# Second cross attention of a two-layer decoder: value products in two query halves, two tiles behind the scores

## The edit

The value products of a tile are made in two halves of 256 queries, each behind one half tile of scores, and stand two tiles behind the scores in place of one. TensorE's order in a tile becomes E0 M0 E1, first half of the products, E2 M1 E3, second half. The exponentials have 12 slots in all windows. There are two running maxima, used in turn, and their turning between windows is put between the E bursts of the next window's first tile: the first M burst of the new pair waits for the first half of the reduction alone. The sums of a pair are copied to a staging tile and stored by DMA over the queries that are no longer needed, so that the separate tiles for the heads go.

```diff
+    HALF = BANK // 2
+    BEHIND = 2
-    E_RING, M_RING, P_RING = 3, 2, 6
+    E_RING, M_RING, P_RING = 3, 2, 12
...
-        heads = [outer.sb(f"heads{g}", [P, T]) for g in range(G)]
...
-            run_max = ph.sb("run_max", [P, GH, BANK])
+            run_max = [ph.sb(f"run_max{b}", [P, GH, BANK]) for b in range(2)]
+            head_sums = ph.sb("head_sums", [P, BANK])
...
-                    def weigh(e, a, s, loads, start, stop):
+                    def weigh(a, s, loads, part, start, stop):
...
+                        cut = slice(0, BANK) if start else slice(part * HALF, (part + 1) * HALF)
                         for j in range(GH):
-                            last = nc.tensor.matmul(ps_o[j * ROWS:j * ROWS + VC, :],
+                            last = nc.tensor.matmul(ps_o[j * ROWS:j * ROWS + VC, cut],
                                                     value_tile[s][:, j * VC:(j + 1) * VC],
-                                                    prob_slot(e, s, j), start=start, stop=stop,
+                                                    prob_slot(s, j)[:, cut], start=start, stop=stop,
                                                     skip_group_check=True)
...
-                        a = er * UNROLL + (e * KT + s - 1)
+                        a = er * UNROLL + (e * KT + s - BEHIND)
...
+                            if e is not None:
+                                exp_scores(e, er, s, 0)
                             if turning:
                                 turn_maxima(window - 1, 0)
+                            elif m is not None:
+                                max_scores(m, mr, s, 0)
+                            if e is not None:
+                                exp_scores(e, er, s, 1)
+                                weigh_before(e, er, s, 0)
+                                exp_scores(e, er, s, 2)
+                            if turning:
                                 turn_maxima(window - 1, 1)
+                            elif m is not None:
+                                max_scores(m, mr, s, 1)
+                            if e is not None:
+                                exp_scores(e, er, s, 3)
+                                weigh_before(e, er, s, 1)
+                            if turning:
+                                if m is not None:
+                                    pe.wait_ge(max_found, 2 * window - 1)
+                                    max_scores(m, mr, s, 0)
+                                pe.wait_ge(max_found, 2 * window)
                                 nc.tensor.transpose(ps_m[1][:, 0, 0:P], neg_max[:, :], consts["ident"][:, :])\
                                     .then_inc(max_turned, 1)
                                 if m is not None:
                                     pe.wait_ge(max_split, window)
+                                    max_scores(m, mr, s, 1)
-                            for half in range(2):
-                                if e is not None:
-                                    exp_scores(e, er, s, 2 * half)
-                                    exp_scores(e, er, s, 2 * half + 1)
-                                if m is not None:
-                                    max_scores(m, mr, s, half)
-                                if e is not None and half == (1 if e == PAIRS - 1 else 0):
-                                    weigh_before(e, er, s)
...
+                    def store_heads(p):
+                        pool.wait_ge(heads_kept, p + 1)
+                        pool.dma_start(q_heads[p // 2][:, p % 2 * BANK:(p % 2 + 1) * BANK].bitcast(F32),
+                                       head_sums[:, :]).then_inc(heads_stored, 16)
```

More of the change, by code:

```diff
@@ L1484, in cross_attention_1 @@
             value_tile = [ph.sb(f"value_tile{s}", [P, GH * VC]) for s in range(UNROLL)]
-            probs = [ph.sb(f"probs{r}", [P, BANK]) for r in range(P_RING)]
+            probs = [ph.sb(f"probs{r}", [P, BANK]) for r in range(P_RING - 2)]
             max_hi = ph.sb("max_hi", [GH * 4, P], F32R)
@@ L1507, in cross_attention_1 @@
             heads_kept = ph.sem("heads_kept")
+            heads_stored = ph.sem("heads_stored")
             def wait(engine, sem, count):
@@ L1521, in max_slot @@
                 return banks[:, 2 * n:2 * n + 2, :]
-            WIDE_E, WIDE_P = 6, 12
+            WIDE_E = 6
             def score_bank(e, s, j):
@@ L1528, in score_bank, with prob_slot @@
                 return ps_e[n] if n < E_RING else ps_m[(n - E_RING) // 2][:, (n - E_RING) % 2, :]
-            def prob_slot(e, s, j):
-                n = (GH * s + j) % (WIDE_P if e == PAIRS - 1 else P_RING)
-                if n < P_RING:
+            def prob_slot(s, j):
+                n = (GH * s + j) % P_RING
+                if n < P_RING - 2:
                     return probs[n][:, :]
-                if n < P_RING + GH:
-                    return run_max[:, n - P_RING, :]
-                return xn_t[:, (n - P_RING - GH) * BANK:(n - P_RING - GH + 1) * BANK]
+                return xn_t[:, (n - P_RING + 2) * BANK:(n - P_RING + 3) * BANK]
             def ring(e, r, n, narrow, wide):
@@ L1600, in place_maxima @@
                                     part[j * 4:(j + 1) * 4, :].bitcast(F32)).then_inc(max_placed, 16)
-                    for w in range(1, PAIRS + 1):
-                        place_maxima(w - 1)
+                    def store_heads(p):
+                        pool.wait_ge(heads_kept, p + 1)
+                        pool.dma_start(q_heads[p // 2][:, p % 2 * BANK:(p % 2 + 1) * BANK].bitcast(F32),
+                                       head_sums[:, :]).then_inc(heads_stored, 16)
+                    for w in range(1, PAIRS + 2):
+                        if w <= PAIRS:
+                            place_maxima(w - 1)
+                        if w >= 2:
+                            store_heads(w - 2)
@@ L1605, in _ @@
+                    pool.wait_ge(heads_stored, PAIRS * 16)
                 @block.tensor
                 def _(pe):
-                    def weigh(e, a, s, loads, start, stop):
-                        pe.wait_ge(exp_done, a * GH + GH)
-                        pe.wait_ge(value_loaded[s], loads * 16)
+                    def weigh(a, s, loads, part, start, stop):
+                        if part == 0:
+                            pe.wait_ge(exp_done, a * GH + GH)
+                            pe.wait_ge(value_loaded[s], loads * 16)
+                        elif start:
+                            return
+                        cut = slice(0, BANK) if start else slice(part * HALF, (part + 1) * HALF)
@@ L1615, in weigh, with weigh_before @@
                                                     skip_group_check=True)
-                        last.then_inc(pv_done, 1)
-                    def weigh_before(e, er, s):
-                        a = er * UNROLL + (e * KT + s - 1)
-                        r = er + e * ROUNDS + (1 if s else 0)
+                        if part or start:
+                            last.then_inc(pv_done, 1)
+                    def weigh_before(e, er, s, part):
+                        a = er * UNROLL + (e * KT + s - BEHIND)
+                        r = er + e * ROUNDS + (1 if s >= BEHIND else 0)
@@ L1622, in weigh_before @@
                         if not isinstance(a, int):
-                            weigh(e, a, (s - 1) % UNROLL, r, False, False)
+                            weigh(a, (s - BEHIND) % UNROLL, r, part, False, False)
                         elif a >= 0:
-                            if a % KT == 0 and a:
+                            if a % KT == 0 and a and part == 0:
                                 pe.wait_ge(heads_kept, a // KT)
-                            weigh(a // KT, a, (s - 1) % UNROLL, r, a % KT == 0, a % KT == KT - 1)
+                            weigh(a, (s - BEHIND) % UNROLL, r, part, a % KT == 0, a % KT == KT - 1)
@@ L1651, in turn_maxima @@
                                 last = nc.tensor.transpose(ps_m[half][:, j, i * P:(i + 1) * P],
-                                                           run_max[:, LATER[half] + j, i * P:(i + 1) * P],
+                                                           run_max[p % 2][:, LATER[half] + j, i * P:(i + 1) * P],
                                                            consts["ident"][:, :])
@@ L1662, in step @@
                             turning = s == 0 and isinstance(mr, int) and mr == 0 and 0 < window <= PAIRS
+                            if e is not None:
+                                exp_scores(e, er, s, 0)
                             if turning:
-                                if e is not None:
-                                    exp_scores(e, er, s, 0)
                                 turn_maxima(window - 1, 0)
-                                if e is not None:
-                                    exp_scores(e, er, s, 1)
-                                turn_maxima(window - 1, 1)
-                                if e is not None:
```

(70 more changed lines are left out.)

## What the kernel has to compute

```python
q = query @ Wq.T                      # query: layernorm(x), 1024 x 128
k = key @ Wk.T                        # key, value: ctx_1024, 6404 x 128
v = value @ Wv.T
scale = emb_dim ** (-0.5)
scores = jnp.einsum('bhsd,bhtd->bhst', q * scale, k)
weights = jax.nn.softmax(scores, axis=-1)
heads = jnp.einsum('bhst,bhtd->bhsd', weights, v)
out = heads.transpose(0, 2, 1, 3).reshape(b, -1, emb_dim)
return out @ Wo.T
```

## Where the time went without the edit

| what | value |
|---|---|
| median of 3 runs | 2435.49 us (2434.74 to 2452.38) |
| profiled execution: its time, its span | 2422.53 us, 2420.8 us |
| PE busy | 2073.1 us (86%) |
| DVE busy | 1777.8 us (73%) |
| ACT busy | 1472.2 us (61%) |
| second cross attention, first to last E scores | 1170.9 to 2351.7 us |
| mean granted clock of TensorE, whole span | 0.897 |
| the same from 1200 to 2200 us, in twenty stretches of 50 us | 0.906, from 0.50 to 1.00 |

### Its profile

One profiled execution on the slowest core, in us unless ns is written; L12 is line 12 of the kernel. 1 busy time (PEld: TensorE's weight loads), 2 busy tenths in 40 slices (PEclk: granted clock), 3 DMA queues, 4 the chain that ended last, 5 costly groups with the idle time before them and its releaser, 6 DMA issues. The chain is left out here.

```text
span 2420.8 us, 45469 instructions
## 1 busy us (share of the span) xinstructions
PE 2073.1 (86%) x12458; PEld 1154.3 (48%) x12458; DVE 1777.8 (73%) x2358; ACT 1472.2 (61%) x2828; POOL 35.3 (1%) x73
## 2 busy tenths in 40 slices
PE   7999999989999996966888988888888888888773
PEld 5888888866998785622222222222222222222111
DVE  6888888856665554899788577886888888887007
ACT  5777777746664321600376466775777777677894
POOL 0000000000000000000000000000000000000000
PEclk9999999999999897955598578996999999899895
DMA  4000000000000102111121111221222222121110
GB/s 133 7 7 6 6 6 3 4 3 1 0 0 1 49 25 54 48 29 29 34 52 50 35 47 46 54 54 40 54 53 54 55 52 54 48 54 48 36 37 24
DMA packets 192534, 84.50 MB, mean 35 GB/s; under 512 B 75669, under 2 KB 188698, under 8 KB 192218
## 3 DMA queue, kind: packets, MB, share of 16 engines
q1 hardware_dynamic: 190426, 83.59, 12.9%
q0 software_dynamic: 2048, 0.14, 0.1%
HBM read 21.98 MB, written 0.52 MB: 9 GB/s over the span
## 5 line engine op out<-in xcount | busy, mean ns | idle before, releaser
L1758 DVE TENSOR_TENSOR ca1s_run_max<-ca1s_banks,ca1s_run_max 128x1024 f32<-128x1024 f32 x800 | 960.1, 1224 | 178.1 <-PE ca1s_banks L1641 160.2
L1711 ACT ACTIVATE ca1s_probs<-ca1s_banks 128x512 f32<-128x512 f32 x1530 | 794.2, 612 | 477.4 <-PE ca1s_banks L1633 475.2
L1633 PE MATMUL ca1s_banks<-ca_q_heads,ca1s_key_tile 32*128 32x512 f32 x1632 | 509.4, 514 | 158.6 <-ACT ca1s_probs L1711 158.6
L1633 PEld LDWEIGHTS ca1s_banks<-ca_q_heads,ca1s_key_tile 32*128 32x128 f32 x1632 | 203.8, 198 | 718.7 <-ACT ca1s_probs L1711 586.1
L1641 PE MATMUL ca1s_banks<-ca_q_heads,ca1s_max_key_tile 32*128 32x512 f32 x1632 | 467.5, 573 | 52.8 <-DVE ca1s_run_max L1758 35.4
L1612 PE MATMUL ca1s_banks<-ca1s_probs,ca1s_value_tile 128*9 128x512 f32 x3060 | 457.7, 661 | 15.0 <-ACT ca1s_probs L1711 7.7
L1641 PEld LDWEIGHTS ca1s_banks<-ca_q_heads,ca1s_max_key_tile 32*128 32x128 f32 x1632 | 173.5, 208 | 112.5 <-DVE ca1s_run_max L1758 66.7
L400 ACT ACTIVATE sa_turned_hi<-sa_ps_turn 128x512 fp32r<-128x512 f32 x256 | 139.3, 596 | 121.6 <-PE sa_ps_turn L281 121.5
L434 DVE TENSOR_REDUCE sa_neg_max<-sa_ps_scores 128x1 f32<-128x1024 f32 x128 | 155.7, 1217 | 45.8 <-PE sa_ps_scores L271 45.8
L492 DVE TENSOR_TENSOR sa_turned_lo<-sa_ps_turn,sa_turned_hi 128x512 fp32r<-128x512 f32 x256 | 163.8, 682 | 2.2 <-ACT sa_turned_hi L400 2.2
L362 ACT ACTIVATE sa_probs<-sa_ps_scores,sa_neg_max 128x1024 f32<-128x1024 f32 x128 | 142.9, 1116 | 4.8 <-DVE sa_neg_max L434 4.8
(11 more groups left out here) (366 smaller groups left out, 2368.6 us busy)
## 6 DMA issues: line engine op xcount, KB each, us to landing
ca1s_max_key_tile<-ca1s_keys SPq DMA_DIRECT2D x408, 64.0 KB, 1.8
ca1s_key_tile<-ca1s_keys SPq DMA_DIRECT2D x408, 64.0 KB, 1.8
ca1s_value_tile<-ca1s_values SPq DMA_DIRECT2D x408, 18.0 KB, 1.7
ca1k_ctx<-in_ctx_t SPq DMA_DIRECT2D x17, 192.0 KB, 2.4
early_ctx_t<-in_ctx_t SPq DMA_DIRECT2D x1, 3202.0 KB, 12.1
sa_w<-in_w_heads SPq DMA_DIRECT2D x16, 192.0 KB, 2.4
moe_w_in<-in_w_moe_in SPq DMA_DIRECT2D x8, 352.0 KB, 3.5
moe_w_down<-in_w_moe_down SPq DMA_DIRECT2D x8, 192.0 KB, 2.4
```

What stands on the lines that cost most here:

```text
L1633: nc.tensor.matmul(score_bank(e, s, j), key_tile[s][j * ROWS:(j + 1) * ROWS, :], queries(e, j), start=True, stop=True).then_inc(e_ready, 1)
L1711: nc.scalar.activation(prob_slot(e, s, j), score_bank(e, s, j), ACT.Exp, scale=scale)\
L1758: nc.vector.tensor_tensor(run, max_slot(m, s, half), run, ALU.max)\
```

## Timing with the edit

The edit cost 4.2% of the run time.

The changed kernel takes 2544.02 us (median of 4 executions, 2537.52 to 2555.4) against 2443.93 us for the kernel before (4 executions, 2434.74 to 2534.7). The ratio is 1.0424, with a 95% interval of 1.0365 to 1.0482: slower, where 2332 us were forecast. Executions of one kernel differ with the mean clock that TensorE is granted; the comparisons leave disturbed ones out, and where the executions of an experiment fall into two groups both are given.

What follows compares the result with a forecast made beforehand. With the TensorE-ScalarE alternation gone, VectorE was to bound full-clock tiles at about 2.5 us and TensorE half-clock tiles at 3.5 us; savings of 72 and 28 us, 100 us in all, gave 2332 us, between 2290 and 2410.

Steps and rivals of the forecast that it cites:

- That ring is gone: Seven windows, full clock: products and exponentials alternating between TensorE and ScalarE close the 2.74 us tile; two tiles behind ends this.
- The sum: Seven windows: 300 tiles at 0.24 us (72 us) plus 55 at 0.5 us (28 us), 100 us saved in all.
- 0.24 us a tile: Seven windows at full clock: saving per tile, from about 2.74 us to VectorE's about 2.5 us, 72 us over 300 tiles.
- VectorE's bound at 2.5 us: Seven windows at full clock: VectorE's two maxima bound the tile at about 2.5 us, TensorE needing about 2.1 us.
- The last window stays ScalarE's: Last window of the second cross attention: ScalarE remains its bound; no saving or loss was put on it.
- forecast of 3.5 us at the half clock: Seven windows at half clock: TensorE is the bound, a tile falls from 4.0 to an estimated 3.5 us.
- The strongest way to a slower kernel: Seven windows: denser bursts or shorter gaps keep the clock at half, 1250 us for 1045, kernel 2640 us; slower 0.07.
- The 55 tiles: Seven windows: some 55 tiles put at half clock from the mean clock of 0.906, saving 0.5 us each, 28 us.
- "a few" us at the end: End of the kernel: storing the last heads costs a few microseconds.

## Afterwards

### Why the prediction was wrong

**Main cause.** The change put a new wait on the path, in the queue that loads the tiles. The value products now stand two tiles behind the scores, and there are three value buffers, so a buffer comes free a tile later. SyncE issues each value load ahead of the next tile's key loads and waits in place for that buffer; so the keys go out only after the second half of the products, and TensorE waited 186.7 us for them in the seven windows that run scores and maxima together. With nothing changed but the value loads issued one tile later, that wait was 0.6 us, the seven windows took 862.0 us in place of 1106.0, and the kernel 2214.24 us in place of 2544.02, some 8% under the kernel before (ratio 0.9171). With the products back to one tile behind, and all else as changed, the wait was 0.9 us and the kernel took 2230 to 2235 us in two executions and 2285 to 2286 us in two. Each of the two edits alone takes the wait away.

The trace's queue rows show the mechanism: value load at 1901.40, 0.15 us after the products' end, then the loads of the two key tiles (for the maxima and for the scores) at 1902.09 and 1902.78, then scores at 1904.68. The Trainium skill (Perfetto Trace Analysis, section DMA Instruction — HWDGE (DVE, Sync)) draws the semaphore wait of such a DMA in the issuing sequencer, ahead of the descriptors, and says that the DMA engines of this chip don't wait on semaphores themselves. The trace agrees: the loads behind the waiting one go out about 0.7 us apart after it, though the keys' own buffers had long been free (by the program they wait only for the scores and maxima of three tiles back).

**"That ring is gone": right, and not enough.** I said that the products two tiles behind would find their exponentials done, and they do: TensorE's 154.3 us of waits for ScalarE at the scores fell to 27.5 us. The step that failed was to count only TensorE, ScalarE and VectorE as able to close the period after that. The sum had no term for the loads, though the timeline that I read has their issue rows, and the change left the value buffers at three while the distance grew by a tile. Nor was the second tile needed against the ring: with the products one tile behind, and halves, order and twelve slots as changed, TensorE waited 2.7 us for ScalarE at the scores and a tile took 2.25 us just as well.

**"0.24 us a tile", at full clock: right in sign once the loads are out of the way, and too small.** I put VectorE's bound at 2.5 us. With the value loads one tile later it was busy 50.00 of 50 us, one maximum started 1.13 us after the other, and the tile took 2.25 us: 0.45 us less than before, on average over 50 us. The duration of one instruction (1.22 us) was longer than its distance to the next. The seven windows then took 201.2 us less than in the kernel before (862.0 for 1063.2), twice the 100 us of the sum; part of that is the mean granted clock in them, 0.96 for 0.90.

**"The last window stays ScalarE's": wrong, and the larger share.** 67.5 us of the 114.9 us between the two profiled executions lie there. At the opening TensorE waited twice for late keys (0.44 and 1.37 us); around the end of the second wait the granted clock fell to 0.50, and it stayed there for the 176 us that were left. At that clock TensorE needs 3.38 us a tile and was busy throughout. I had taken the forecast of 3.5 us at the half clock for windows with maxima, and not asked what halves cost where ScalarE needs only 1.92 us. The Trainium skill (TensorE: Matmul & The Clock Gate, HAM oscillation — how this bites in real kernels) tells of a kernel whose DMA waits in every tile bring the clock down again and again. The trace agrees on the fall, behind a wait of 1.37 us; on the stay it goes further, since TensorE was then busy 175.89 of 176.00 us and the clock did not come back.

That the late keys are needed for this loss is shown: with the keys in time in all pairs, and the products still in halves, the last window ran at 1.00 from its start to its end and took 109.4 us, and the four executions lie between 2208.78 and 2217.36 us. Why the clock stayed down is open. The halved products alone don't hold it: with the value loads later in the last pair alone the same opening (waits of 0.43 and 1.22 us) brought the clock to 0.50, and after 16 us with the same scores and halves it was back at 1.00. That window took 117.1 us. Two executions of that kernel took 2475 us and two 2548 to 2550 us, and the slower two have no trace. With whole products in the last pair and the keys late, the clock went up and down (0.80 and 0.86 over two stretches of 50 us) and the kernel took 46 us less than the changed one.

**The half clock in the seven windows.** The strongest way to a slower kernel that I gave, half clock throughout from denser bursts, did not happen in the changed kernel: the mean clock from 1200 to 2200 us rose from 0.91 to 0.94. It is not out of reach: with the products whole everywhere and the keys late, in one execution, the mean clock over the seven windows was 0.62 and they took 1382.8 us, for a cause that stays open. The 55 tiles that I put at the half clock were some 49 by the figures I used (a mean of 0.906 is 188 of 1000 us at the half clock, at 4.0 us a tile, over 1045 us), 3 us of the sum. The price at half clock, 3.5 us a tile, was near: with the value loads later a tile at half clock took 3.40 us, from 1800.47 to 1803.87:

```profile
1800.47 0.79 PE L1679 MATMUL ca1s_banks<-ca_q_heads,ca1s_key_tile 32*128 32x512 f32 x1
...
1803.87 0.79 PE L1679 MATMUL ca1s_banks<-ca_q_heads,ca1s_key_tile 32*128 32x512 f32 x1
```

**What the halves cost.** At full clock half of the products takes 0.55 us until the next scores (1902.11 to 1902.66), the whole took 0.97, so 0.13 us a tile; this was not the cause, since with halves the tile reached 2.25 us. The Trainium skill (TensorEngine Tiling, Key Properties) says that a change of tiling mode drains the engine; no run here separates that drain from the rest of the 0.13 us.

**The end.** I put "a few" us at the end for the store of the last heads; the stretch behind the last scores grew by 9.7 us, and by 8 to 10 us in the experiments too. It was not taken apart.

### What to carry to other kernels

When work is moved further behind its producer, every buffer that it reads is held longer: count the buffers' life in tiles, and look at what the load of that buffer stands in front of in its queue. A load that waits for a buffer should stand behind the loads that the next step needs first, and a trace's queue rows show this before the change is made. Read an engine's floor from a long run without a gap, as the distance from start to start, and not from the duration of one instruction.

### What was not expected of the hardware

TensorE stayed at the half clock for 176 us while the profile has it busy 175.89 of them, with pairs of 32-row scores and halved 9-column products nearly alone. The same work came back to 1.00 after 16 us in another run, and with all keys in time the clock was 1.00 from the start. And 128x1024 maxima from PSUM, of 1.22 us each by the trace, followed one another every 1.13 us.
